# Decoder prologue on eight cores: order of loads, waits of the bias matmul, and the steps in which the wide weights are split

**Profiler page.** How to read it: one execution, slowest core, us unless ns; L and a number is a source line. 1 busy time by engine, 2 the same in 40 slices (tenths; PEclk the granted TensorE clock), 3 DMA queues, 4 the chain that set the end, 5 groups by cost and what they waited for, 6 DMA issues and landing times.

```text
span 439.0 us, 8834 instructions; the slowest of 8 cores (435.1 to 439.0 us)
## 1 busy us (share of the span) xinstructions
PE 379.3 (86%) x3329; PEld 305.2 (70%) x3329; DVE 314.5 (72%) x744; ACT 228.4 (52%) x379; POOL 198.1 (45%) x242
## 2 busy tenths in 40 slices
PE   2869877989999998979999997967988999997784
PEld 1445565669798986869999997834655777664464
DVE  2589936767886887783667774598999889652885
ACT  3359752553544655362222233256888988774431
POOL 3176793332312545330144423275676656641442
PEclk9999987998999999998999999996999999966998
DMA  6600000000170000030048730000000000000001
GB/s 96 210 0 2 2 0 1 1 8 1 51 247 1 0 2 2 1 64 1 1 93 96 88 98 0 1 1 1 9 7 10 9 2 1 1 2 0 1 12 39
DMA packets 13206, 12.83 MB, mean 29 GB/s; under 512 B 4219, under 2 KB 11563, under 8 KB 12780
## 3 DMA queue, kind: packets, MB, share of 16 engines
q1 hardware_dynamic: 13164, 12.26, 13.3%
HBM read 9.64 MB, written 2.62 MB: 28 GB/s over the span
## 4 chain that ended last, share of the span: by engine, by line
PE 60%; DVE 17%; issue 9%; ACT 7%; POOL 4%; DMA 2%; SPq 1%; POOLq 0%; DVEq 0%; ACTq 0%
PE banks L425 7%; PE banks L1361 6%; PE banks L414 4%; PE banks L441 4%; PE banks L1346 3%; PE banks L1347 3%; PE banks L1348 3%; PE banks L1039 3%; PE banks L1075 3%; PE banks L1050 3%; PE banks L1017 2%; PE banks L1064 2%; DVE narrow_b_row_max L560 2%; DVE narrow_b_scores L554 2%; PE banks L1770 2%
## 5 line engine op out<-in xcount | busy, mean ns | idle before, releaser
L348 POOL TENSOR_TENSOR narrow_b_scores<-narrow_b_scores,narrow_b_row_max 128x1024 f32<-128x1024 f32 (+1 forms) x32 | 49.7, 1562 | 22.7 <-DVE narrow_b_row_max L560 22.7
L1406 ACT ACTIVATE moe_gate<-banks 128x512 f32<-128x512 f32 x32 | 19.1, 597 | 62.0 <-PE banks L1348 62.0
L965 POOL TENSOR_TENSOR cross_probs<-cross_exps,cross_inv_sums 128x616 f32<-128x616 f32 x16 | 19.5, 1219 | 62.9 <-DVE cross_inv_sums L1232 62.9
L425 PE MATMUL banks<-ident,narrow_b_scores 128*128 128x128 f32 (+1 forms) x256 | 37.3, 292 | 5.1 <-ACT narrow_b_scores L478 4.2
L1472 DVE TENSOR_TENSOR moe_hidden<-moe_gate,banks 128x512 f32<-128x512 f32 x32 | 22.0, 686 | 25.8 <-ACT moe_gate L1406 25.7
L425 PEld LDWEIGHTS banks<-ident,narrow_b_scores 128*128 128x128 f32 (+1 forms) x256 | 30.0, 152 | 14.7 <-ACT narrow_b_scores L478 8.2
L348 POOL TENSOR_TENSOR narrow_a_scores<-narrow_a_scores,narrow_a_row_max 128x1024 f32<-128x1024 f32 x16 | 30.7, 1930 | 20.6 <-DVE narrow_a_row_max L560 20.6
L484 ACT COPY narrow_b_probsT<-banks 128x1024 f32<-128x1024 f32 (+1 forms) x32 | 32.4, 1013 | 12.9 <-PE banks L425 12.6
L1361 PE MATMUL banks<-moe_wd,moe_hidden 128*128 128x128 f32 x256 | 34.3, 277 | 0.8 <-DVE moe_hidden L1472 0.5
L1361 PEld LDWEIGHTS banks<-moe_wd,moe_hidden 128*128 128x128 f32 x256 | 31.2, 191 | 1.6 <-issue 0.8
L478 ACT ACTIVATE narrow_b_scores<-narrow_b_scores 128x1024 f32<-128x1024 f32 (+1 forms) x32 | 28.7, 898 | 5.1 <-POOL narrow_b_scores L348 5.0
(11 more groups left out here) (278 smaller groups left out, 1135.7 us busy)
## 6 DMA issues: line engine op xcount, KB each, us to landing
bias_lines<-self_line SPq DMA_DIRECT2D x1, 2048.0 KB, 24.1
moe_gate_raw<-in_moe_gate SPq DMA_DIRECT2D x1, 1024.0 KB, 6.2
moe_up_raw<-in_moe_up SPq DMA_DIRECT2D x1, 1024.0 KB, 10.3
moe_wd<-in_moe_down SPq DMA_DIRECT2D x1, 1024.0 KB, 11.9
self_bias<-bias_lines SPq DMA_DIRECT2D x1, 1024.0 KB, 6.0
x_all<-in_x SPq DMA_DIRECT2D x4, 128.0 KB, 5.7
self_w<-in_self_w SPq DMA_DIRECT2D x2, 256.0 KB, 3.1
cross_w_raw<-in_cross_wq SPq DMA_DIRECT2D x1, 512.0 KB, 8.2
```

The costliest lines, as they stand in the source:

```text
L348: pool.tensor_tensor(scores, scores, self.buf.row_max[:, chunk, :].unsqueeze(2).to_broadcast([TOK, 8, self.KL]), ALU.subtract).then_inc(se ...
L425: last = pe.transpose(self.banks_probsT[0:self.KL, h * TOK:(h + 1) * TOK], self.buf.scores[:, chunk, h, 0:self.KL], self.core.ident[:, :])
L965: pool.tensor_tensor(self.probs[:, r % 2, :, :], self.exps[:, r % 2, :, :], self.inv_sums[:, r % 2, :].unsqueeze(2).to_broadcast([TOK, 8, ...
L1406: act.activation(self.gate[:, e % 2, :, :], self.bank_gate[e % 2].rearrange("p (f t) -> p f t", f=self.F_TILES), ACT.Silu).then_inc(self.g ...
```

**Timings so far.**

- median of 3 runs: 444.02 us
- the profiled execution: 440.83 us, span 439.0 us
- TensorE, VectorE, ScalarE, GpSimd busy: 86%, 72%, 52%, 45% of the span
- GpSimd busy between 49 and 62 us: 13.00 of 13.00 us
- TensorE busy between 74 and 90 us: 15.76 of 16.00 us
- load of the mask, issue to landing: 7.76 us
- loads of x, issue to landing: 5.7 us (median of 4)

**Task.**

```python
x = x + self_attention(layernorm(x))      # 16 heads of 8, causal, W_qkv, W_proj        (phase 0, "narrow")
x = x + cross_attention(layernorm(x), ctx)  # 16 heads of 64, 77 context tokens, causal   (phase 1, "wide")
x = x + mixture_of_8_experts(layernorm(x))
x = x + self_attention(layernorm(x))      # with a relative bias
x = x + cross_attention(layernorm(x), ctx)  # 16 heads of 8, masked
x = layernorm(x + gated_columns(x))
```

**Patch.** What is waited for, loaded and split where.

The setup loads of the first attention (mask, then bias row) are issued ahead of x's pair 1, and the mask ahead of the bias row. The bias matmul waits for the scaled weights alone; the VectorE instruction that adds the bias row moves from step 0, quarter 1 to step 1, quarter 0. Each of the two raw wide weights has a semaphore of its own. Rounding and subtracting the wide weights move to step 0, quarter 3 (query) and step 1, quarter 2 (value), on ScalarE and GpSimd alike. Buffer life spans follow.

```diff
 (NarrowBuffers)
-        self.scores = sb("scores", [TOK, 4, 8, TOK])
+        self.scores = sb("scores", [TOK, 4, 8, TOK], span=(4 * phase, last))
 (NarrowAttention.setup_sync)
-        sync.dma_start(self.bo_wide[:, :], d["b"].to_broadcast([TOK, C])).then_inc(self.loaded, 16)
...
             sync.dma_start(to[:, :], source).then_inc(self.loaded, 16)
             self.loads = 2 if self.base == 0 else 4
+        sync.dma_start(self.bo_wide[:, :], d["b"].to_broadcast([TOK, C])).then_inc(self.loaded, 16)
 (NarrowAttention.setup_vector)
-        dve.wait_ge(self.loaded, 16 * self.loads)
         if self.mask is not None:
+            dve.wait_ge(self.loaded, 16 * self.loads)
 (NarrowAttention.setup_tensor)
         pe.wait_ge(self.scaled, 1)
-        pe.wait_ge(self.loaded, 16 * self.loads)
+        if self.relative is not None:
+            pe.wait_ge(self.loaded, 16 * self.loads)
 (WideAttention)
-        self.w_hi = sb("w_hi", [C, 2, HEADS * DK], F32R, at - 2, at + 3)
-        self.w_lo = sb("w_lo", [C, 2, HEADS * DK], F32R, at - 2, at + 3)
+        self.w_hi = sb("w_hi", [C, 2, HEADS * DK], F32R, at - 4, at + 3)
+        self.w_lo = sb("w_lo", [C, 2, HEADS * DK], F32R, at - 4, at + 3)
...
-            sync.dma_start(self.raw[:, which, :], source).then_inc(self.raw_loaded, 16)
+            sync.dma_start(self.raw[:, which, :], source).then_inc(self.raw_loaded[which], 16)
...
-        act.wait_ge(self.raw_loaded, 32)
+        act.wait_ge(self.raw_loaded[which], 16)
 (decoder_program: queue, GpSimd, ScalarE, VectorE)
+                    self0.setup_sync(sync)
                     core.load_pair(sync, d["x"], 1)
-                    self0.setup_sync(sync)
...
-                    if step == 3 and r >= 2:
-                        cross0.split_weights_gpsimd(pool, r - 2)
+                    if (step, r) in ((0, 3), (1, 2)):
+                        cross0.split_weights_gpsimd(pool, step)
...
-                    if step == 2 and r % 2 == 0:
-                        cross0.setup_scalar(act, r // 2)
+                    if (step, r) in ((0, 3), (1, 2)):
+                        cross0.setup_scalar(act, step)
...
-                    if (step, r) == (0, 1):
-                        self0.setup_vector(dve)
+                    if (step, r) == (1, 0):
                         self0.finish_setup_vector(dve)
```

More of the change, by code:

```diff
@@ L237, in __init__ @@
         self.k_bias = sb("k_bias", [C, QUADS])
-        setup = (min(4 * phase - 4, 9), max(0, 4 * phase))
+        setup = (min(4 * phase - 4, 9), max(1, 4 * phase))
         self.bv_wide, self.bo_wide = sb("bv_wide", [C, TOK], span=setup), sb("bo_wide", [TOK, C], span=setup)
@@ L877, in sem @@
             return core.sem(f"{name}_{what}")
-        self.raw_loaded, self.loaded, self.prepared, self.projected, self.rounded, self.lo_ready, self.b_out_ready = (
-            sem(what) for what in ("raw_loaded", "loaded", "prepared", "projected", "rounded", "lo_ready", "b_out_ready"))
+        self.raw_loaded = [sem("q_raw_loaded"), sem("v_raw_loaded")]
+        self.loaded, self.prepared, self.projected, self.rounded, self.lo_ready, self.b_out_ready = (
+            sem(what) for what in ("loaded", "prepared", "projected", "rounded", "lo_ready", "b_out_ready"))
         self.zeroed = sem("zeroed")
```

**Predicted.** Up to 70 us a chain of waits across engines was taken to set the pace, from about 74 us TensorE. Terms of 0.6 + 0.8 + 0.9, about 2.3 us, off some 443 us gave 440.5 us, range 436 to 445.

**After the run.** The edit cost 1.3% of the run time.

The changed kernel takes 449.04 us (median of 4 runs, 446.03 to 450.38), the kernel before 443.73 us (median of 4). The ratio is 1.0131, 95% interval 1.0099 to 1.0164, that is some 5.8 us more on 443. A time of 440.5 us was forecast, about 0.5% less. The 473.29 us among the runs of before was a disturbed execution; ratios leave such runs out, and in the profile of the kernel with two waits put back the lengths of TensorE's stop are read from the two undisturbed cores.

What follows compares the result with a forecast made beforehand.

Steps and rivals of the forecast that it cites:

- The second subtraction delays a chunk of pair 0 in step 1: Step 1, GpSimd: the early subtraction delays a chunk by about a microsecond, hidden by VectorE's pace, so nothing in the sum.
- Pair 1's normalise: Narrow phase, VectorE: held until 13.10 us before the change, it can start up to a microsecond earlier.
- the strongest other side: x's pair 1 lands late, its normalise slips past 13.10 us, step 1's subtraction pushes chunks onto the chain: 446 us.
- The bias matmul out of the way: First term, at 12.03 us: without the mask wait, the 0.77 us matmul leaves the path, gaining about 0.6 us.
- The rounding off ScalarE's chain: Second term, at 40.55 us: rounding takes 1.04 us of ScalarE on the chain; moving it gains 0.5 to 1.0 us.
- The subtraction off GpSimd's chain in step 3: Third term, at 57.56 us: of a 2.34 us subtraction about 0.9 us comes back, as ScalarE's copy also needs TensorE's transposes.
- what is gained ahead of that mostly stays: From about 74 us on TensorE has almost no idle time, so earlier gains mostly last to the end.

**Why the prediction was wrong.**

The kernel became slower, 1.0131, where about 0.5% faster was forecast. The main cause is two losses in the first 33 us that the change itself brings in: VectorE's two setup copies, which now run beside GpSimd's early subtraction, take 3.98 us instead of 0.86, and x's pair 1 lands at 12.5 us instead of 6.5, behind the setup loads that were put ahead of it. With pair 1 loaded ahead and the copies moved to where GpSimd is idle, all else as changed, the kernel took 443.21 us, a ratio of 1.0028: 1.03%, or 4.6 of the 5.8 us. A third loss, a stop of TensorE at about 250 us, came with a moved tile: with that tile moved once more, the kernel took 441.71 us, a ratio of 0.9971, another 0.57% (2.5 us).

Step by step:

- **"The second subtraction delays a chunk of pair 0 in step 1 by about a microsecond, which VectorE's pace there should hide."** This step failed, and it cost most. The early subtraction was priced by GpSimd's own time alone. It does delay the chunk on GpSimd (the early subtraction runs from 27.04 to 29.42 us, and the chunk's begins at 29.38 instead of 26.67), and this is hidden: with the subtraction put back, and with it kept early but the copies moved, pair 3's statistics came at the same 35.0 us. But VectorE's cast and copy in the same quarter ended only behind GpSimd's two instructions (29.48 and 31.82 us, against 29.42 and 31.27). With GpSimd's order kept and only the copies moved, they took 0.19 and 0.69 us, and pair 3 came 2.9 us earlier. The Trainium skill, on the page "SBUF — State Buffer", section "Who interferes with whom", says that VectorE's copies and casts in a 2-port mode share a port pair with GpSimd and that the one that issues first holds it for its whole instruction. The trace agrees: when the copies started ahead of GpSimd (26.51 and 26.62 against 26.67 us), they took 0.18 and 0.68 us, and GpSimd's instruction took 2.38 us in place of 1.9; when they came second they waited out the subtraction. The profile counts this wait as busy time.
- **Pair 1's normalise "can start up to a microsecond earlier".** It started 1.3 us later, at 14.38 instead of 13.10 us. The changed order put pair 1 behind the mask and a bias row that lands in 8.0 us. The forecast knew this way and gave it as the strongest other side, with 446 us, but did not count it in its sum. It is not the main loss alone: with pair 1 put ahead and the copies left, the ratio was 1.0152. With pair 1 ahead the normalise started at 8.6 us (median of the cores).
- **The bias matmul out of the way, 0.6 us.** Right once the loads don't spoil it: with pair 1 ahead, the first scores started at 14.07 to 14.31 us instead of 14.79, and pair 2's statistics came 0.5 to 0.8 us earlier.
- **The rounding off ScalarE's chain, 0.5 to 1.0 us.** Too high: from pair 3 of the narrow phase to pair 0 of the wide one, the stretch in which the old rounding stood, the kernels that round early take 13.06 us on most cores, those that round at the old place 13.23. The term was 0.2 us.
- **The subtraction off GpSimd's chain in step 3, 0.9 us.** Right in mechanism, and in size only where the clock allows it: the copy of the heads now waits 1.33 us for the transposes behind the wide bias matmul. On cores with some 3 us at 1.2 GHz from pair 0 to pair 1 of the wide phase, that stretch takes 17.2 us with the old subtraction and 16.2 to 16.5 with the early one. With some 7 us at 1.2 GHz it takes 17.1 to 17.7 us with the early one, and the gain is gone: on two cores of the changed kernel, and on five of eight in the kernel with both losses taken out.
- **That "what is gained ahead of that mostly stays", behind 74 us.** Not so. From pair 1 to pair 2 of the wide phase the kernel before took 24.2 to 27.6 us on its cores, the changed one 26.2 to 27.8. TensorE, which on one core had idled 1.5 us of 4 before, and 1.8 and 1.3 us of 4 after, fell to 1.2 GHz for part of the stretch, on most cores once before and twice after. Each further fall goes with some 1.5 to 1.8 us, and cores with as much time at the low clock take within 0.5 us of the same in all kernels. A single repair was partly lost there: moving the copies away gained 2.9 us at pair 3 and 1.4 us at the end. Why the clock falls once or twice isn't settled: the kernel with all three repairs had 27.6 to 29.3 us there in its profiled execution.
- **The tile that moved** was in no term. The new life spans shift the line of the second self-attention, the source of its 2 MB store. In the changed kernel TensorE stopped for 1.1 to 2.05 us on every core at about 250 us, in the old one on none. Putting two waits back into TensorE's stream left the stop (1.03 and 1.82 us on two cores); moving the line to a third place, off a multiple of 256 bytes as the old one, removed it on all eight. The stop ends 2.2 to 2.5 us after the load of TensorE's next block of code starts, and that load starts at 15.7 to 16.4 us from the store's issue with the line at the old or the third place, and at 18.1 to 19.4 us on the cores that stop. The Trainium skill's page "Runtime: NRT & Kernel Launch", section "Instruction fetch mechanics", says that code is fetched in blocks of 16 KiB by DMA, at a cost that is mostly hidden; the 0.02 MB packets on the code queue agree, but here, beside a 2 MB store, it was not hidden.

The forecast of about 2.3 us is thus found again only in part: 0.29% (0.05 to 0.53%), 1.3 us, with all three losses removed.

**What to carry to other kernels.**

Before an instruction of GpSimd's is moved, look up which copies, casts and scalar operations of VectorE's it will run beside, and move one of the two: the price is the rest of the other engine's instruction, and it shows as busy time, not as a wait. Keep what is needed first ahead of setup loads in the queue: pair 1's statistics began at 6.7 us ahead of them and at 12.5 us behind. When life spans of tiles change, compare the places of far-off tiles too, and read the place from the kernel as built, since a padded tile may land elsewhere. Compare the kernels at a marker in each phase, as two of the losses here, the clock's and the stop's, lay far behind the lines that were edited.

**What was not expected of the hardware.**

- A load of 64 KB from one row of 512 B landed in 8.0 us, one of 64 KB from 128 rows in 3.5 us, in the same queue and 0.5 us apart. On three cores of the kernel before the same row landed in 3.0 to 3.2 us, so it need not be the row.
- The same 2 MB store from SBUF took 22.2 or 22.3 us on all cores from byte 143872 and 23.0 to 24.1 us from bytes 102848 and 215680. The faster store was the worse one: TensorE's code started to load 18 to 19 us after its issue instead of about 16. The Trainium skill's page "DMA: Bandwidth & Descriptors", section "How a descriptor splits into AXI transactions", says that a start off a 256 B boundary costs extra beats; 143872 lies on such a boundary and the other two don't, so the stores' times agree. How this delays the load of code stays open.
- A cast of 77 columns took 0.19 us alone and up to 1.56 us beside GpSimd's subtraction, eight times as long.
